# Mixture of experts behind attention: later experts' weights split by VectorE alone, one layer per block

## The chip, the cores and the metric

One core of a Trainium2 chip runs one program. The metric is device time in microseconds of one execution, the median of several.

## What is computed

One transformer layer on x[8, 512, 256] in float32: layer norm, attention with 16 query heads of width 16 and one shared key and value head, residual; then layer norm and a mixture of 8 experts, of which each token uses 2. The part that matters here, cut from the reference:

```python
xf = x.reshape(B * S, D)                      # 4096 tokens, D = 256
scores = xf @ Wr + br
_, top_idx = jax.lax.top_k(scores, K)         # K = 2 of E = 8
mask = jax.nn.one_hot(top_idx, E).sum(-2) > 0
router_weights = jax.nn.softmax(jnp.where(mask, scores, -jnp.inf), axis=-1)
h = jax.nn.gelu(jnp.einsum('td,edp->etp', xf, W1) + b1[:, None, :])   # 256 -> 1024
y = jnp.einsum('etp,epd->etd', h, W2) + b2[:, None, :]                # 1024 -> 256
out = jnp.einsum('te,etd->td', router_weights, y)
```

## The kernel before, in words

The attention stage goes over the eight sequences and also routes: it writes, for each expert, the list of its tokens to memory. Then a table is built (on VectorE, counted by the semaphore `table`) that cuts the lists into 71 blocks of at most 128 tokens of one expert, in the order of the experts, and the **expert stage** goes over these blocks. The function `blocks` unrolls it: blocks 0 and 1, then a loop of 11 rounds of six blocks, then the last three. The dynamic blocks learn their expert from a code word in `blocks_i`, which each engine that needs it loads into registers (`block_of`, line 371): the expert e of this block, the expert of the block before, the half of the weight buffer that e uses, and `new`, 1 in the first block of each of the experts 1 to 6.

Matmuls are exact enough in fp32r only if each operand is split in two: a high part (the value rounded by the copy into an fp32r tile) and a low part (the value less the high part). Three matmuls then stand for one (`PASSES`, line 1503). This holds for the tokens of a block (`xgT`), for the hidden activations (`hTs`) and for the **weights**: `raw` holds one expert's W1 and W2 as they come from memory (2048 columns each, 1 MB each), `W` holds the high and the low part of two experts, one per half of the buffer.

A block t runs so, engine by engine (each engine has its own queue, in the order of the code, and waits on semaphores):

- TensorE (`body`, line 1546): `hidden_T(t)`, eight transposes of the hidden rows `hs` into the banks T; `layer1(t+1)`, 12 matmuls of 512 columns into S (line 1515), which waits for the weights (`w_lo[0]`) and for the low part of xgT (`xg_lo`); `block_xT(t+2)`, two transposes of gathered rows into M; `layer2(t)`, 24 matmuls of 256 columns into PV or S2 (line 1537), which waits for `w_lo[1]` and for the low part of hTs (`h_lo`).
- ScalarE (line 741): two gelus per half of the hidden values (high part hTs, line 749, and the full value hG, line 750); `evac_h1(t+1)`, the copy of layer 1's second half from S to `hs` (line 734); `high_xgT(t+2)` (line 728).
- VectorE (line 1211): bias add into hT, two halves (line 1218, waits for the transposes); `rows_out(t-1)` (line 1202); the split of the next expert's layer 1 if `new`; the low part of hTs, two halves (line 1231, waits for the gelus); `weigh_rows(t-1)` (line 1208); `evac_h0(t+1)`, the copy of layer 1's first half (line 1184); `low_xgT(t+2)` (line 1190); the split of the next expert's layer 2 if `new`.
- GpSimd (line 592): the indirect gather of block t+3 (line 575); its part of the layer 1 split; the indirect scatter with add of block t-1 (line 587); its part of the layer 2 split.
- SP: the loads of the weights into `raw` (lines 480 to 483), each of which waits until the expert before it has been split (`w_lo`).

A **split** of one layer is, on VectorE, a copy of all 2048 columns from `raw` to the high part (line 1157) and the subtraction that gives the low part (`split_low`, line 377) for the last 768 columns; GpSimd subtracts the first 1280 (POOL_PART) once the copy is done. Both count up `w_lo`, two for each expert and layer.

## Time and profile before

| | us |
|---|---|
| median of 3 runs (1257.32 to 1261.06) | 1259.72 |
| span of the profiled execution | 1257.5 |
| busy: TensorE / VectorE / ScalarE / GpSimd | 1056.7 / 809.5 / 470.5 / 439.7 |
| the first matmul of the expert stage starts at | 712 |

The span is from the first to the last instruction of one execution. Busy times are sums over instructions; on an engine, an instruction is shown to start a little before the one before it has ended. In the timelines the last number in brackets is the idle time ahead of an instruction and what ended it.

### The profile page before, as it was taken

How to read it: one execution, taken by the hardware profiler on the slowest of the kernel's cores; microseconds unless marked ns; L12 is line 12 of the kernel's file. 1: busy time of each engine (PE TensorE's matmuls, PEld its weight loads, DVE VectorE, ACT ScalarE, POOL GpSimd, SP SyncE). 2: the span in 40 equal slices, each digit the busy share in tenths (PEclk: the TensorE clock that was granted, in tenths of full speed). 3: DMA queues.
4: the chain of work that ended last, by engine and by line, in shares of the span. 5: the costliest groups of instructions: out<-in, count | busy, mean ns of one | idle time of the engine just before them, and what ended most of it. 6: DMA issues, size and time to landing. Idle time of an engine off the chain costs nothing.

```text
span 1257.5 us, 24922 instructions
## 1 busy us (share of the span) xinstructions
PE 1056.7 (84%) x6849; PEld 817.8 (65%) x6903; DVE 809.5 (64%) x1734; ACT 470.5 (37%) x884; POOL 439.7 (35%) x420
## 2 busy tenths in 40 slices
PE   3779798797897978979883389898989898999995
PEld 1446565564655645556552279797979797988995
DVE  5967666675666766678325266767666666666663
ACT  1024434343343443434450134343434343443442
POOL 4120202204123041220222454646564646446442
PEclk9779989898898998989996599898989898999998
DMA  6230120211202112021001232323232323321221
GB/s 222 51 132 23 28 60 3 51 34 24 66 4 51 35 25 63 4 51 35 20 18 34 86 92 40 97 34 96 39 92 42 92 38 69 64 41 30 36 35 15
DMA packets 51417, 65.03 MB, mean 52 GB/s; under 512 B 10593, under 2 KB 40099, under 8 KB 51093
## 3 DMA queue, kind: packets, MB, share of 16 engines
q1 hardware_dynamic: 35364, 46.30, 12.2%
q0 software_dynamic: 15984, 17.86, 8.8%
q8 instruction: 38, 0.62, 0.2%
q14 instruction: 31, 0.25, 0.1%
HBM read 33.91 MB, written 18.02 MB: 41 GB/s over the span
## 4 chain that ended last, share of the span: by engine, by line
PE 61%; DVE 15%; issue 13%; POOL 6%; DMA 2%; ACT 2%; SPq 1%; DVEq 1%; ACTq 0%; POOLq 0%
PE S L1515 15%; PE PV L1537 9%; PE S L1537 8%; PE T L1256 5%; PE S L1316 4%; PE PV L1367 4%; DVE nmax L865 4%; PE T L1333 4%; POOL expert_lists L517 3%; PE M L1391 3%; PE M L1256 3%; POOL qraw L498 2%; PE T L1346 2%; DVE qraw L809 2%; DVE hTs L1231 2%
## 5 line engine op out<-in xcount | busy, mean ns | idle before, releaser
L657 ACT ACTIVATE prob<-T 128x512 f32<-128x512 f32 x320 | 188.9, 597 | 289.6 <-PE T L1333 288.6
L865 DVE TENSOR_REDUCE nmax<-S 128x1 f32<-128x384 f32 (+3 forms) x352 | 208.3, 636 | 82.2 <-PE S L1318 80.9
L1515 PE MATMUL S<-W,xgT 128*128 x852 | 217.2, 404 | 2.0 <-DVE xgT L1190 1.8
L1316 PE MATMUL S<-KS,Q 128*128 128x384 f32 (+3 forms) x512 | 166.3, 387 | 56.0 <-DVE nmax L865 33.9
L749 ACT ACTIVATE hTs<-hT 128x512 fp32r<-128x512 f32 x142 | 88.7, 624 | 299.6 <-DVE hT L1218 299.6
L1333 PE MATMUL T<-Q,K 128*128 128x384 f32 (+3 forms) x512 | 189.8, 440 | 9.2 <-DMA Q<-mT 9.2
L1218 DVE TENSOR_TENSOR hT<-T,biasT 128x512 f32<-128x512 f32 x142 | 91.5, 686 | 137.9 <-PE T L1256 137.9
L1515 PEld LDWEIGHTS S<-W,xgT 128*128 128x128 f32 x852 | 156.4, 190 | 36.2 <-issue 4.9
L587 POOL DMA_INDIRECT out<-yrow,slot_now x71 | 119.7, 1686 | 153.9 <-DVE yrow L1208 140.8
L1316 PEld LDWEIGHTS S<-KS,Q 128*128 128x128 f32 x512 | 104.6, 207 | 67.9 <-DVE nmax L865 41.4
L1537 PE MATMUL PV<-W,hTs 128*128 x864 | 123.5, 304 | 28.0 <-DVE hTs L1231 28.0
L1231 DVE TENSOR_TENSOR hTs<-hG,hTs 128x512 fp32r<-128x512 f32 x142 | 116.5, 824 | 40.9 <-ACT hG L750 40.9
L1537 PEld LDWEIGHTS PV<-W,hTs 128*128 128x128 f32 x864 | 116.4, 208 | 29.8 <-issue 29.7
L492 POOL TENSOR_TENSOR rstd<-veps,minus_half 128x4 f32<-128x4 f32 x16 | 16.4, 1026 | 314.9 <-DVE veps L781 314.9
L1318 PE MATMUL S<-cstb 128*128 128x128 bf16 x512 | 118.2, 238 | 0.0
L1537 PE MATMUL S<-W,hTs 128*128 x840 | 110.7, 289 | 4.3 <-DVE hTs L1231 4.3
L1333 PEld LDWEIGHTS T<-Q,K 128*128 128x128 f32 x512 | 102.6, 200 | 12.0 <-issue 3.6
L1537 PEld LDWEIGHTS S<-W,hTs 128*128 128x128 f32 x840 | 104.2, 192 | 5.0 <-issue 5.0
L1346 PE MATMUL T<-cstb 128*128 128x512 bf16 x267 | 105.2, 394 | 1.7 <-ACT prob L657 1.7
L517 POOL DMA_INDIRECT expert_lists<-entry,pos x64 | 65.1, 1016 | 111.6 <-DVE entry L992 94.5
L1367 PE MATMUL PV<-prob,V 128*32 128x512 f32 (+3 forms) x1024 | 91.3, 458 | 5.4 <-ACT oT L663 5.4
L575 POOL DMA_INDIRECT xg<-xn_rows,tok_now x71 | 72.4, 1020 | 59.5 <-POOL tok_now L572 57.8
(157 smaller groups left out, 1455.6 us busy)
## 6 DMA issues: line engine op xcount, KB each, us to landing
raw<-in_L_ffn_W SPq DMA_DIRECT2D x16, 1024.0 KB, 5.3
Q<-qhi SPq DMA_DIRECT2D x128, 64.0 KB, 2.0
xres<-in_L_attn_x SPq DMA_DIRECT2D x8, 512.0 KB, 4.6
Q<-qlo SPq DMA_DIRECT2D x64, 64.0 KB, 2.0
out<-xres SPq DMA_DIRECT2D x8, 512.0 KB, 2.9
xn_rows<-xh SPq DMA_DIRECT2D x8, 512.0 KB, 2.9
xg<-xn_rows,tok_now POOLq DMA_INDIRECT x71, 2.8
out<-yrow,slot_now POOLq DMA_INDIRECT x71
```

The lines of the kernel that those rows point to most:

```text
L517: pool.indirect_dma_start(out=list_dram[:, :], out_offset=bass.IndirectOffsetOnAxis(ap=pos[:, c, i:i + 1], axis=0), in_=entry[:, c, i, :], ...
L587: pool.indirect_dma_start(out=out_rows, out_offset=bass.IndirectOffsetOnAxis(ap=slot_now[par][:, 0:1], axis=0), in_=yrow[par][:, :], in_of ...
L657: act.activation(prob[:, k, :], TT[k % 2][:, :], ACT.Exp).then_inc(exps, 1)
L865: dve.tensor_reduce(nmax[:, qt, h:h + nh], S[n % 3][:, 0:nh * w].rearrange("p (h w) -> p h w", h=nh), AX.X, ALU.max, negate=True).then_inc ...
L1231: dve.tensor_tensor(hTs[1][:, part, :], hG[:, part, :], hTs[0][:, part, :].bitcast(F32), ALU.subtract).then_inc(h_lo, 1)
L1316: pe.matmul(S[n % 3][:, w * i:w * i + w], QQ[par][:, h // 2, P * qt:P * qt + P], KS[h % 2][:, 0:w], start=True, stop=True)
L1318: last = pe.matmul(S[n % 3][:, w * i + P * qt:w * i + w], identb, cstb[:, CB_S + 3 * P:CB_S + 4 * P], start=False, stop=True, skip_group_c ...
L1333: return pe.matmul(bank[:, at:at + w], KK[par][h % 2][:, P * kt:P * kt + P], QQ[par][:, h // 2, P * kt:T], start=False, stop=True, skip_gr ...
L1346: pe.matmul(bank[:, :], identb, mask, start=True, stop=True)
L1367: last = pe.matmul(PV[32 * j:32 * j + 32, P * kt:T], Va[par][:, kt, :], prob[:, slot, at:at + T - P * kt], start=(kt == 0), stop=(kt == 2) ...
L1515: last = pe.matmul(S[c][:, :], xgT[par][rows][:, P * k:P * k + P], Wf[:, bass.ds(2 * WE * half + WE * part + F * k + 512 * c, 512)], start ...
L1537: last = pe.matmul(Y[par][:, 0:D], hTs[rows][:, k, :], Wf[:, bass.ds(2 * WE * half + WE * part + HALF + D * k, D)], start=(k == 0 and n == ...
```

## The change

VectorE makes the whole low part of every expert's weights but the first (2048 columns in place of 768), GpSimd none of it. Layer 1 of the next expert is split in the first block of an expert, behind `weigh_rows` and ahead of `low_xgT`. Layer 2 is split one block later, as the last thing of the block, for which the code word gets a further bit, `new_before`, and the table one more operation. ScalarE copies both halves of layer 1 to `hs`; `evac_h0` goes from VectorE. The counts of `w_lo` follow: two for expert 0, one for each later one. In the loop GpSimd no longer reads the code word.

```diff
--- before.py
+++ after.py
@@ -65,7 +65,7 @@
 PREP = 15
 ROUTE = 32
 R_SCORES, R_MASKS, R_DIFF, R_RANK = 1, 20, 21, 25
-TABLE, ROWS_AT, IDS_AT = 30, 13, 22
+TABLE, ROWS_AT, IDS_AT = 31, 13, 23
 
 
 C_ID, C_MA, C_MB, C_SA, C_SB, C_REV, C_BASE, C_CNT, C_BLK, C_COL, C_IDS = (
@@ -371,8 +371,8 @@
         def block_of(eng, t):
 
 
-            code = eng.value_load(blocks_i[0:1, bass.ds(t, 1)], min_val=0, max_val=2 * E * E - 1)
-            return (code // 2) % E, code // (2 * E), (code // 2) % 2, code % 2
+            code = eng.value_load(blocks_i[0:1, bass.ds(t, 1)], min_val=0, max_val=4 * E * E - 1)
+            return (code // 2) % E, (code // (2 * E)) % E, (code // 2) % 2, code % 2, code // (2 * E * E)
 
         def split_low(eng, m, cols, half):
 
@@ -479,7 +479,7 @@
             steps(sp, prologue, step, lambda: store(B - 1))
             for e in range(1, E):
                 for m in range(2):
-                    sp.wait_ge(w_lo[m], 2 * e)
+                    sp.wait_ge(w_lo[m], e + 1)
                     weights(e, m)
             sp.wait_ge(added, 16 * MAX_BLOCKS)
 
@@ -592,22 +592,10 @@
             def body(t, par, following):
 
                 first = isinstance(t, int) and t == 0
-                if following and not first:
-                    e, _, half, new = block_of(pool, t)
                 if not (isinstance(t, int) and t + 3 >= MAX_BLOCKS):
                     gather(t + 3, 1 - par, True)
-                if first:
-                    split(0, 2, 1)
-                elif following:
-                    with pool.If(new):
-                        split(0, e + 2, 1 - half)
                 if not first:
                     scatter(t - 1, 1 - par)
-                if first:
-                    split(1, 2, 1)
-                elif following:
-                    with pool.If(new):
-                        split(1, e + 2, 1 - half)
 
             gather(0, 0, False)
             gather(1, 1, False)
@@ -727,15 +715,16 @@
                     act.wait_ge(f1_full, 2 * t - 2)
                 act.activation(xgT[par][0][:, :], M[0][:, 0:D], ACT.Copy).then_inc(xg_hi, 1)
 
-            def evac_h1(t):
-                act.wait_ge(f1_full, 2 * t + 2)
-                if not (isinstance(t, int) and t == 0):
-                    act.wait_ge(htr_full, 2 * t)
-                act.activation(hs[:, 512:1024], S[1][:, :], ACT.Copy).then_inc(hs1, 1)
+            def evac_h(t):
+                for c in range(2):
+                    act.wait_ge(f1_full, 2 * t + c + 1)
+                    if c == 0 and not (isinstance(t, int) and t == 0):
+                        act.wait_ge(htr_full, 2 * t)
+                    act.activation(hs[:, 512 * c:512 * c + 512], S[c][:, :], ACT.Copy).then_inc((hs0, hs1)[c], 1)
 
             act.wait_ge(table, TABLE)
             high_xgT(0, 0)
-            evac_h1(0)
+            evac_h(0)
             high_xgT(1, 1)
 
             def body(t, par, following):
@@ -749,7 +738,7 @@
                     act.activation(hTs[0][:, 4 * c:4 * c + 4, :], half, ACT.Gelu_apprx_tanh).then_inc(h_hi, 1)
                     act.activation(hG[:, 4 * c:4 * c + 4, :], half, ACT.Gelu_apprx_tanh).then_inc(gelu_s, 1)
                 if following:
-                    evac_h1(t + 1)
+                    evac_h(t + 1)
                 if following == 2:
                     high_xgT(t + 2, par)
 
@@ -1149,39 +1138,37 @@
             dve.scalar_tensor_tensor(out=code_f[:, 1:MAX_BLOCKS], in0=blk_f[:, 0:MAX_BLOCKS - 1], scalar=2.0 * E,
                                      in1=code_f[:, 1:MAX_BLOCKS], op0=ALU.mult, op1=ALU.add).then_inc(table, 1)
             did(19)
+            dve.scalar_tensor_tensor(out=code_f[:, 1:MAX_BLOCKS], in0=next_f[:, 0:MAX_BLOCKS - 1],
+                                     scalar=2.0 * E * E, in1=code_f[:, 1:MAX_BLOCKS],
+                                     op0=ALU.mult, op1=ALU.add).then_inc(table, 1)
+            did(20)
             dve.tensor_copy(blocks_i[:, :], code_f[:, :]).then_inc(table, 1)
 
-            def split(m, count, half):
+            def split(m, count, half, cols):
 
                 dve.wait_ge(raw_in[m], 16 * count)
                 dve.tensor_copy(Wf[:, bass.ds(2 * WE * half + HALF * m, HALF)], raw[:, HALF * m:HALF * m + HALF])\
                    .then_inc(w_hi[m], 1)
                 dve.wait_ge(w_hi[m], count)
-                split_low(dve, m, VECTOR_COLS, half).then_inc(w_lo[m], 1)
+                split_low(dve, m, cols, half).then_inc(w_lo[m], 1)
 
             dve.wait_ge(exps, GROUPS * T_BANKS * B)
-            split(0, 1, 0)
-            split(1, 1, 0)
+            split(0, 1, 0, VECTOR_COLS)
+            split(1, 1, 0, VECTOR_COLS)
             dve.wait_ge(rows_in, 16)
             dve.tensor_copy(ids_f[:, 0, :], ids_r[:, :, 0]).then_inc(table, 1)
             dve.tensor_copy(ids_f[:, 1, :], ids_r[:, :, 1].bitcast(F32)).then_inc(table, 1)
             dve.wait_ge(slots_full, 1)
             dve.tensor_copy(sl_f[:, :], M[1][:, 0:MAX_BLOCKS]).then_inc(table, 1)
             dve.tensor_copy(slot_gate[:, :], M[1][:, MAX_BLOCKS:2 * MAX_BLOCKS]).then_inc(table, 1)
-            for n, final in ((23, slots), (27, slot_tok)):
+            for n, final in ((24, slots), (28, slot_tok)):
                 did(n)
                 dve.tensor_scalar(sl_g[:, :], sl_f[:, :], float(N), -float(N), ALU.is_ge, ALU.mult).then_inc(table, 1)
-                did(n + 2 if n == 23 else n + 1)
+                did(n + 2 if n == 24 else n + 1)
                 dve.tensor_tensor(sl_f[:, :], sl_f[:, :], sl_g[:, :], ALU.add).then_inc(table, 1)
-                did(n + 3 if n == 23 else n + 2)
+                did(n + 3 if n == 24 else n + 2)
                 dve.tensor_copy(final[:, :], sl_f[:, :]).then_inc(table, 1)
             did(TABLE)
-
-            def evac_h0(t):
-                dve.wait_ge(f1_full, 2 * t + 1)
-                if not (isinstance(t, int) and t == 0):
-                    dve.wait_ge(htr_full, 2 * t)
-                dve.tensor_copy(hs[:, 0:512], S[0][:, :]).then_inc(hs0, 1)
 
             def low_xgT(t, par):
                 dve.wait_ge(xg_hi, t + 1)
@@ -1191,7 +1178,6 @@
                                   ALU.subtract).then_inc(xg_lo, 1)
 
             low_xgT(0, 0)
-            evac_h0(0)
             low_xgT(1, 1)
 
             def rows_out(t, par, e):
@@ -1210,7 +1196,8 @@
 
             def body(t, par, following):
                 first = isinstance(t, int) and t == 0
-                e, e_before, half, new = block_of(dve, t)
+                second = isinstance(t, int) and t == 1
+                e, e_before, half, new, new_before = block_of(dve, t)
                 for c in range(2):
                     dve.wait_ge(htr_full, 2 * t + c + 1)
                     if not first:
@@ -1220,11 +1207,6 @@
                                       ALU.add).then_inc(z_s, 1)
                 if not first:
                     rows_out(t - 1, 1 - par, e_before)
-                if first:
-                    split(0, 2, 1)
-                elif following:
-                    with dve.If(new):
-                        split(0, e + 2, 1 - half)
                 for c in range(2):
                     dve.wait_ge(gelu_s, 2 * t + c + 1)
                     part = slice(4 * c, 4 * c + 4)
@@ -1232,15 +1214,18 @@
                                       ALU.subtract).then_inc(h_lo, 1)
                 if not first:
                     weigh_rows(t - 1, 1 - par)
-                if following:
-                    evac_h0(t + 1)
+                if first:
+                    split(0, 2, 1, slice(0, HALF))
+                elif following:
+                    with dve.If(new):
+                        split(0, e + 2, 1 - half, slice(0, HALF))
                 if following == 2:
                     low_xgT(t + 2, par)
-                if first:
-                    split(1, 2, 1)
-                elif following:
-                    with dve.If(new):
-                        split(1, e + 2, 1 - half)
+                if second:
+                    split(1, 2, 1, slice(0, HALF))
+                elif not first:
+                    with dve.If(new_before):
+                        split(1, e_before + 2, (e_before + 1) % 2, slice(0, HALF))
                 if not following:
                     rows_out(t, par, e)
                     weigh_rows(t, par)
@@ -1504,8 +1489,8 @@
 
             def layer1(t, par):
 
-                e, _, half, _ = block_of(pe, t)
-                pe.wait_ge(w_lo[0], 2 * e + 2)
+                e, _, half, _, _ = block_of(pe, t)
+                pe.wait_ge(w_lo[0], e + 2)
                 pe.wait_ge(xg_lo, t + 1)
                 for c in range(2):
                     if not (isinstance(t, int) and t == 0):
@@ -1526,8 +1511,8 @@
 
             def layer2(t, par):
 
-                e, _, half, _ = block_of(pe, t)
-                pe.wait_ge(w_lo[1], 2 * e + 2)
+                e, _, half, _, _ = block_of(pe, t)
+                pe.wait_ge(w_lo[1], e + 2)
                 if not (isinstance(t, int) and t < 2):
                     pe.wait_ge(y_s, t - 1)
                 for k in range(KF):
```

## Rows read from the trace of the kernel before

**Rows 1.** The page: busy time, share of the span, and instructions of each engine.

```profile
PE 1056.7 (84%) x6849; PEld 817.8 (65%) x6903; DVE 809.5 (64%) x1734; ACT 470.5 (37%) x884; POOL 439.7 (35%) x420
```

**Rows 2.** The chain of waits from 797 us on: start, duration, what.

```profile
840.53 0.87 PE T L1256 x8
...
844.42 2.85 PE PV L1537 x24
847.26 0.87 PE T L1256 x8
...
851.93 3.37 DVE hTs L1231
855.49 5.39 PE S L1537 x24
860.88 0.87 PE T L1256 x8
...
1233.56 0.87 PE T L1256 x8
```

**Rows 3.** Windows: PE, PEld, DVE, ACT, POOL busy, granted clock, DMA share, GB/s.

```profile
847.00:861.00 14.00, 9.66 (x52) 8.84 (x51) 10.99 (x12) 3.07 (x6) 9.88 (x7) 0.76 0.38 97
861.00:915.00 54.00, 53.97 (x369) 49.18 (x368) 33.60 (x64) 24.55 (x48) 27.76 (x33) 1.00 0.28 56
```

**Rows 4.** The chain of waits from 640 to 800 us: the transposes of block 1.

```profile
732.24 0.87 PE T L1256 x8
```

**Rows 5.** TensorE's timeline: layer 2 of block 0, then of block 9, and block 10.

```profile
727.70 4.55 PE L1537 MATMUL PV<-W,hTs 128*128 x24 [4.09 <-DVE hTs L1231]
...
790.13 3.10 PE L1537 MATMUL S<-W,hTs 128*128 x24
793.07 1.03 PE L1256 MATMUL T<-cst,hs 128*128 128x128 f32 x8
793.86 3.02 PE L1515 MATMUL S<-W,xgT 128*128 x12
```

**Rows 6.** VectorE's timeline: an ordinary block (9), then an expert's first block (10).

```profile
787.21 1.29 DVE L1218 TENSOR_TENSOR hT<-T,biasT 128x512 f32<-128x512 f32 x2 [2.25 <-PE T L1256]
...
789.12 0.69 DVE L1231 TENSOR_TENSOR hTs<-hG,hTs 128x512 fp32r<-128x512 f32 x1 [0.29 <-ACT hG L750]
...
791.03 0.68 DVE L1184 COPY hs<-S 128x512 f32<-128x512 f32 x1
791.63 0.41 DVE L1190 TENSOR_TENSOR xgT<-M,xgT 128x256 fp32r<-128x256 f32 x1
...
795.49 1.29 DVE L1157 CAST W<-raw 128x2048 f32 x1
796.99 0.96 DVE L381 TENSOR_TENSOR W<-raw,W 128x768 f32 x1 [0.21 <-DVE W L1157]
797.87 3.97 DVE L1231 TENSOR_TENSOR hTs<-hG,hTs 128x512 fp32r<-128x512 f32 x2
...
804.35 0.96 DVE L381 TENSOR_TENSOR W<-raw,W 128x768 f32 x1 [0.19 <-DVE W L1157]
```

**Rows 7.** GpSimd's timeline in block 10.

```profile
797.23 3.45 POOL L381 TENSOR_TENSOR W<-raw,W 128x1280 f32 x1 [1.48 <-DVE W L1157]
...
803.08 2.56 POOL L587 DMA_INDIRECT out<-yrow,slot_now  x1 [1.80 <-DVE yrow L1208]
```

**Rows 8.** ScalarE's timeline in block 9.

```profile
790.69 0.38 ACT L728 ACTIVATE xgT<-M 128x256 fp32r<-128x256 f32 x1
```

**Rows 9.** Attention stage: two of TensorE's waits in its timeline, then windows behind each.

```profile
254.33 0.38 PE L1316 MATMUL S<-KS,Q 128*128 128x256 f32 x1 [1.43 <-DVE nmax L865]
...
320.00 0.45 PE L1316 MATMUL S<-KS,Q 128*128 128x384 f32 x1 [1.77 <-DVE nmax L865]
...
256.00:259.00 3.00, 3.00 (x30) 1.70 (x28) 3.00 (x9) 1.69 (x4) 0.00 (x0) 1.00 0.01 3
...
322.00:325.00 3.00, 3.00 (x9) 2.20 (x9) 0.56 (x1) 0.60 (x1) 0.00 (x0) 0.54 0.40 96
```

## The prediction

> **What bounds the kernel now.** I read the page first, then the chain of waits through the expert blocks, then each engine's timeline in one ordinary block and in one block that begins a new expert. TensorE is busy 84% of the span and VectorE 64% [rows 1]. The change touches nothing before the expert blocks except one small operation on the block table, so only the last 530 us matter. In the chain an ordinary block is TensorE from end to end: the eight transposes of the hidden rows start at 840.53 and those of the next block at 847.26, so a block lasts 6.73 to 6.74 us, with no wait in it. The next one, the first block of an expert, goes from 847.26 to 860.88, 13.62 us [rows 2]. In it layer 2 waits for a subtraction of VectorE (hTs, line 1231) that took 3.37 us, and then runs 5.39 us instead of the 2.85 us of other blocks. So an expert's first block costs 6.9 us over its share: about 4.3 us of waiting and 2.5 us of slow TensorE. The windows say why it is slow: mean granted clock 0.76 in that stretch, 1.00 in the next [rows 3]; TensorE had been idle just before the clock fell to its lower level (1.2 GHz), and it worked through before it came back to 2.4 GHz.
>
> Cross-check: the transposes of block 1 start at 732.24 [rows 4] and those of block 69 at 1233.56 [rows 2], 501.3 us for 68 blocks. At 6.74 us these are 458.3; 43.0 are over. Six experts begin in between with a split (experts 1 to 6, 6 x 6.9 = 41); the last 2 us lie at the loop's back edges. Block 0 splits too, and is outside this sum: there layer 2 waited 4.09 us and ran 4.55 us [rows 5], 4.1 + 1.7 = 5.8 us over. So the splits cost 41 + 5.8 = 47 us of the span, and that is all this change can win.
>
> **Why VectorE is late there.** The subtraction of line 1231 takes 0.69 us elsewhere [rows 6]. At 797.87 it takes most of 3.97 us for two of them, and GpSimd's part of the split (line 381, 3.45 us) had started at 797.23 and ended at 800.68; VectorE's subtraction ended 0.6 us after that [rows 6, 7]. It stood still until GpSimd was done. The Trainium skill (SBUF — State Buffer, "Who interferes with whom") names this: a VectorE instruction with two SBUF inputs shares a read port with a GpSimd instruction that reads SBUF, and whoever starts first keeps it to the end. The trace agrees in these two rows.
>
> **Part 1, GpSimd splits nothing after expert 0.** This removes the 3.4 us stop and, with it, the fall of the clock: the whole 47 us. GpSimd's queue also loses the two splits that stood ahead of its scatter and the next gather, and its own reading of the block code.
>
> **Part 2, VectorE takes the other 1280 columns.** Its subtraction of 768 columns takes 0.96 us, of 512 columns 0.69 [rows 6]. The step is 0.265 us per 256 columns, so 2048 columns take 0.96 + 5 x 0.265 = 2.29 us. Copy start to subtraction start is 1.50 us (795.49 to 796.99). So one layer is 1.5 + 2.2 = 3.7 us of VectorE from start to start (an instruction is followed 0.09 us before its shown end).
>
> **Part 3, where it stands.** I count from the start of the transposes, 786.34 (793.07 less 6.73). TensorE: layer 1 of the next block at +0.79 (793.86 in the block after), layer 2 at +3.79 (790.13) [rows 5]. VectorE: bias add +0.87, first hTs +2.78 to +3.47, the copy behind the weighing +4.69, small operand's low part (xgT, line 1190) +5.29, free at about +5.7 until +7.60, the next bias add [rows 6]. So 1.9 us are free and a layer needs 3.7: both splits stick out, once each. Layer 2 starts 0.32 us after the first hTs ends, so there is little slack.
> - First block of an expert. Layer 1's split starts behind the weighing at +4.70; subtraction +6.2; xgT at +8.4, ending +8.8. Layer 1 of the block after next needs xgT and would start at +7.52; with 0.3 us from xgT to the matmul it starts at +9.1. Stall: 1.6 us. The bias add follows at +8.7 instead of +7.6, its hTs ends +11.3, before layer 2 can start (+12.1): nothing more is lost.
> - The block after it. The bias add was at +8.7, so xgT comes 4.42 us behind (787.21 to 791.63), at +13.1; layer 2's split starts +13.45, its subtraction +14.95, and the next bias add +17.15. TensorE's transposes of that block start at +9.1 + 2.93 + 3.01 = +15.0, which would have had the bias add at +15.9. Layer 2 is ready 2.6 + 0.2 us behind the bias add (first hTs end, then 0.2 us to the matmul), +19.95, against +15.0 + 3.8 = +18.8. Stall: 1.1 us.
> - Sum per expert 2.7 us in place of 6.9; six of them save 25. Block 0 and block 1 have the same pair, the first a little shorter as no registers are computed (1.3 + 0.8 = 2.1) in place of 5.8: 3.7 us. Together 28.9 us.
> The largest term is the length of the wide subtraction; 0.4 us more or less on it moves the result by 14 x 0.4 = 5.6 us, since each of 14 splits sticks out.
>
> **Part 4, ScalarE copies both halves of layer 1.** VectorE's hs copy (0.6 us from start to start, 791.03 to 791.63) goes, and ScalarE's xgT copy, now at 790.69 [rows 8], comes 0.5 to 0.6 us later, +4.9. VectorE's xgT then starts at about +5.3, where it is now. The hidden rows are needed by the transposes at +6.73 and are there by +5.0. Nothing, in an ordinary block; the cover is TensorE's own 6.74 us, 1.7 us of it still free at this place.
>
> **Part 5, what queues behind.** Behind VectorE's split stand xgT and the bias add (counted). GpSimd's scatter falls on the split now: in one place of the trace before it did, and it took 2.56 us [rows 7] beside a copy and a subtraction of VectorE. The subtraction there (804.35) took its ordinary 0.96 us [rows 6]. So VectorE isn't held by a scatter, and the scatter is 1 us late, or up to 3.7 us if the whole split shuts it out. The next gather then starts 4 us late at worst, at about +12.6, and its rows are needed at about +18.7: covered, with 3 us to spare. The queue on SP loads the next expert's two halves behind the two splits, with some 50 us to the next expert. One more table operation falls into the wait for the expert lists.
>
> **Rivals.**
> A. The clock still falls. In the attention stage a TensorE wait of 1.43 us left the clock at 1.00 and one of 1.77 us was followed by 0.54 [rows 9]. My stalls are 1.6 and 1.1 us, with full work on both sides, so the first lies between. Each fall costs what it costs now, 2.3 to 2.5 us. If half of the seven first stalls do it: +8 us, 1239. If all seven: +17 us, 1248.
> B. Slower. VectorE's wide subtraction has to wait for GpSimd's scatter (from +5.7 for 1.6 us, so 1.2 us of wait), as its hTs waited for GpSimd's subtraction now. Stalls become 2.8 and 2.3 us, both beyond 1.77, and the clock falls 14 times: 14 x (1.2 + 2.4) = 50 us on 1231, 1281. It decides from 0.4 us of such a wait on, with every stall then lowering the clock. Against it speaks the 0.96 us of the subtraction beside the scatter [rows 6, 7]. The Trainium skill's port rule (same section) would allow it, if a scatter counts as an instruction that reads SBUF; by that rule the time is this 1281.
> C. The splits hide wholly, since an unseen slack takes them: 47 us saved, 1213. The 0.32 us between hTs and layer 2 speak against it. Half of the stalls hidden gives 1221.
> D. Nothing changes: GpSimd isn't what holds hTs, and the wide split costs what it saves, about 1259. The match of the two ends (800.68, 801.2) speaks against it.
>
> **How the numbers follow.** The profiled execution spans 1257.5 us; the median of the runs is 1259.7, 2.2 us more. 1257.5 - 28.9 = 1228.6, plus 2.2: 1231. The forecast's own range, from the length of the subtraction and of the handovers, is 1224 to 1238. Chances: forecast 0.67, A 0.18, C 0.09, B 0.04, D 0.02. A range of 1222 to 1245 leaves out the far parts of B, C and A. 0.3% (3.8 us) is about what a measurement of this kernel can tell from no change: faster 0.92, same 0.03, slower 0.05.
>
> **What would show it.** The hTs subtraction is back to 0.69 us in all 142 cases. The low-part subtraction of 2048 columns takes 2.3 us, GpSimd has only two splits left, the transposes are 6.74 us apart except for two blocks per expert (about 8.3 and 7.8 us). TensorE waits for xgT in one and for hTs in the other. The granted clock stays 1.00 from block 1 on; a clock under 1.00 behind a stall means A. A subtraction well over 2.3 us means B.

## The result, and the profile after

| | before | after |
|---|---|---|
| median of 4 runs, us | 1260.39 | 1228.10 |
| range, us | 1257.32 to 1262.54 | 1224.71 to 1232.27 |
| span of the profiled execution, us | 1257.5 | 1222.9 |
| expert stage (first matmul of layer 1 to the end), us | 543.5 | 514.6 |

The ratio is 0.975 (95% interval 0.973 to 0.977): 32 us faster, where 29 were forecast. The expert stage, which is all that the change touches beside the table, is 543.5 us (from 713.99 to 1257.5) before and 514.6 us (from 708.32 to 1222.9) after: 28.9 us. The other 5.7 us of this profiled execution lie ahead of it, in the attention stage, whose code the change leaves alone. Experiment 8 gives them back.

The page of the kernel after, its first part, against [rows 1]; then the line for the subtraction hTs, first from the page of the kernel before (L1231) and then from that of the kernel after (L1213):

```profile
PE 1040.7 (85%) x6902; PEld 803.2 (66%) x6903; DVE 772.8 (63%) x1664; ACT 497.5 (41%) x955; POOL 408.2 (33%) x405
```

```profile
L1231 DVE TENSOR_TENSOR hTs<-hG,hTs 128x512 fp32r<-128x512 f32 x142 | 116.5, 824 | 40.9 <-ACT hG L750 40.9
```

```profile
L1213 DVE TENSOR_TENSOR hTs<-hG,hTs 128x512 fp32r<-128x512 f32 x142 | 98.3, 693 | 45.7 <-ACT hG L739 45.7
```

VectorE's busy time fell by 37 us, though its subtractions of weights are longer: 18 us are its standing still in hTs (116.5 us of busy time before, 98.3 us now), and its 71 copies to hs are ScalarE's. The mean of hTs is 693 ns, the time of one that nothing holds.

VectorE, TensorE and GpSimd in an expert's first block (54) and the block behind it, in the timeline of the kernel after; it answers to [rows 5, 6, 7]:

```profile
1094.82 1.03 PE L1241 MATMUL T<-cst,hs 128*128 128x128 f32 x8
...
1099.52 1.22 DVE L1150 CAST W<-raw 128x2048 f32 x1
...
1100.90 2.37 DVE L381 TENSOR_TENSOR W<-raw,W 128x2048 f32 x1 [0.16 <-DVE W L1150]
...
1101.54 1.03 PE L1241 MATMUL T<-cst,hs 128*128 128x128 f32 x8
1101.65 1.66 POOL L572 COPY tok_now<-slot_tok 128x1 int32 x1
1103.19 0.41 DVE L1177 TENSOR_TENSOR xgT<-M,xgT 128x256 fp32r<-128x256 f32 x1
...
1108.35 1.23 DVE L1150 CAST W<-raw 128x2048 f32 x1
...
1109.72 1.60 POOL L587 DMA_INDIRECT out<-yrow,slot_now  x1 [4.38 <-issue]
1109.73 2.31 DVE L381 TENSOR_TENSOR W<-raw,W 128x2048 f32 x1 [0.16 <-DVE W L1150]
1109.74 1.03 PE L1241 MATMUL T<-cst,hs 128*128 128x128 f32 x8
...
1117.73 1.03 PE L1241 MATMUL T<-cst,hs 128*128 128x128 f32 x8
1117.84 0.76 POOL L572 COPY tok_now<-slot_tok 128x1 int32 x1
```

The copy (line 1150) starts at 1099.52, 4.70 us behind the transposes at 1094.82, as worked out; the subtraction of 2048 columns takes 2.37 and 2.31 us; xgT (line 1177) comes at 1103.19, when TensorE has been through with the transposes (1101.54 and 1.03) for 0.6 us. The transposes of the four blocks start at 1094.82, 1101.54, 1109.74 and 1117.73: 6.72, 8.20 and 7.99 us. Each split makes itself felt in the interval behind it: the two are 1.47 and 1.26 us over 6.73, together 2.73. (The waits below show 1.2 and 1.0 us of it as idle. The ends of matmuls are modelled, so starts are the better measure.)

TensorE's waits in blocks 3 to 69, first before and then after (engine, line, waited for: us in total, times, longest):

```profile
PE PV L1537 <- DVE hTs L1231: 21.2, 5, 4.4
PE S L1537 <- DVE hTs L1231: 4.3, 1, 4.3
```

```profile
PE S L1500 <- DVE xgT L1177: 6.7, 6, 1.2
PE PV L1522 <- DVE hTs L1213: 4.9, 5, 1.0
PE S L1522 <- DVE hTs L1213: 1.0, 1, 1.0
```

Six waits of 4.1 to 4.4 us have become twelve of 1.0 to 1.2 us. The window (columns as in [rows 3]) over one of the six pairs shows a granted clock of 1.00, where it was 0.76 before:

```profile
784.00:807.00 23.00, 20.83 (x141) 18.65 (x140) 17.83 (x25) 10.40 (x21) 12.89 (x14) 1.00 0.42 121
```

### The profile page after: what moved, and what is told of

It reads as the page before. It is cut to its first block, busy times and chain, and to the rows that moved or that the text cites. A ratio compares the mean times of both kernels' runs of the same rounds, so it can differ in the third digit from the quotient of the medians.

```text
span 1222.9 us, 24430 instructions
## 1 busy us (share of the span) xinstructions
PE 1040.7 (85%) x6902; PEld 803.2 (66%) x6903; DVE 772.8 (63%) x1664; ACT 497.5 (41%) x955; POOL 408.2 (33%) x405
## 4 chain that ended last, share of the span: by engine, by line
PE 54%; DVE 16%; issue 15%; POOL 6%; DMA 4%; ACT 3%; DVEq 1%; SPq 1%; POOLq 0%; ACTq 0%
PE S L1500 12%; PE PV L1522 7%; PE S L1522 7%; PE S L1301 4%; DVE nmax L854 4%; PE PV L1352 4%; PE T L1241 4%; PE T L1331 3%; POOL expert_lists L517 3%; PE T L1318 3%; PE M L1376 2%; POOL qraw L498 2%; PE M L1241 2%; DVE qraw L798 2%; DMA out<-yrow,slot_now 2%
## 5 line engine op out<-in xcount | busy, mean ns | idle before, releaser
L587 POOL DMA_INDIRECT out<-yrow,slot_now x71 | 114.8, 1616 | 167.8 <-DVE yrow L1194 157.3
L1331 PE MATMUL T<-cstb 128*128 128x512 bf16 x320 | 126.6, 396 | 11.0 <-DMA Q<-mT 9.3
L1213 DVE TENSOR_TENSOR hTs<-hG,hTs 128x512 fp32r<-128x512 f32 x142 | 98.3, 693 | 45.7 <-ACT hG L739 45.7
L1522 PE MATMUL PV<-W,hTs 128*128 x864 | 113.4, 288 | 8.2 <-DVE hTs L1213 8.2
L1522 PEld LDWEIGHTS PV<-W,hTs 128*128 128x128 f32 x864 | 106.5, 191 | 10.2 <-issue 10.1
```

What stands on the lines that cost most here:

```text
L587: pool.indirect_dma_start(out=out_rows, out_offset=bass.IndirectOffsetOnAxis(ap=slot_now[par][:, 0:1], axis=0), in_=yrow[par][:, :], in_of ...
L1213: dve.tensor_tensor(hTs[1][:, part, :], hG[:, part, :], hTs[0][:, part, :].bitcast(F32), ALU.subtract).then_inc(h_lo, 1)
L1331: pe.matmul(bank[:, :], identb, mask, start=True, stop=True)
L1522: last = pe.matmul(Y[par][:, 0:D], hTs[rows][:, k, :], Wf[:, bass.ds(2 * WE * half + WE * part + HALF + D * k, D)], start=(k == 0 and n == ...
```

## The experiments

Each is timed against the kernel before on the same chip. The diffs are cut: the counts of `w_lo` that go with an edit, and indices that shift, are left out. The expert stage is read from the profiled execution of each, from the first matmul of layer 1 to the end. It is the sharper number, as the attention stage moves by 7 us from run to run (it ends between 707.1 and 714.1 us).

| run | median, us | ratio (95%) | expert stage, us |
|---|---|---|---|
| before | 1260 | 1 | 543.5 |
| 1 no GpSimd share, old places | 1228.3 | 0.976 (0.972 to 0.981) | 513.9 |
| 2 VectorE does all, old places | 1243.7 | 0.989 (0.985 to 0.992) | 527.8 |
| 3 both layers in one block | 1253.9 | 0.996 (0.993 to 0.998) | 535.5 |
| 4 768 columns only, new places | 1219.1 | 0.969 (0.965 to 0.972) | 503.4 |
| 5 hs copy back on VectorE | 1235.8 | 0.981 (0.977 to 0.986) | 520.7 |
| 6 shared again, new places | 1238.4 | 0.983 (0.979 to 0.988) | 523.2 |
| 7 ScalarE copies the high part | 1214.4 | 0.963 (0.958 to 0.968) | 498.4 |
| 8 the changed kernel again | 1229.6 | 0.975 (0.970 to 0.980) | 515.2 |
| 9 half of GpSimd's share | 1245.8 | 0.985 (0.979 to 0.992) | 533.2 |
| 10 as 6, scatter first | 1236.9 | 0.982 (0.980 to 0.984) | 524.9 |

My theory: GpSimd's subtraction stops VectorE's next instruction with two inputs in SBUF, and the long wait of TensorE that follows lowers its clock; what is left after the change is VectorE's own time beyond its free 1.9 us. The rivals are a VectorE that is late by its own work alone, and stalls that have nothing to do with the width.

**1. GpSimd's share left out.** (VectorE splits expert 1 whole, in block 0; not shown.)

```diff
--- before
+++ 1
-                if first:
-                    split(0, 2, 1)
-                elif following:
-                    with pool.If(new):
-                        split(0, e + 2, 1 - half)
                 if not first:
                     scatter(t - 1, 1 - par)
-                if first:
-                    split(1, 2, 1)
-                elif following:
-                    with pool.If(new):
-                        split(1, e + 2, 1 - half)
```

> The kernel before, with GpSimd's share of the splits of experts 2 to 7 left out (those 1280 columns of the low part are not made; VectorE still makes its 768, in the old places; expert 1 is split whole by VectorE). My theory: of the 6.9 us that an expert's first block was over, GpSimd's hold of VectorE's hTs subtraction is 2.4 us of waiting and, through its length, the 2.5 us of slow TensorE; VectorE's own copy and subtraction ahead of hTs are the other 1.9 us. So the subtraction of line 1231 takes 0.69 us everywhere, the first blocks are about 2.0 us over, and the time is 1230 us if the clock holds at stalls of 1.9 us (up to 1244 if it falls). Rival (GpSimd has no part in it, VectorE is just late): the first blocks stay 6.9 us over, 1259.

Measured: 1228.3 us, expert stage 513.9. TensorE's and VectorE's timelines in the same first block (54):

```profile
1097.68 1.04 PE L1244 MATMUL T<-cst,hs 128*128 128x128 f32 x8
...
1103.35 3.13 PE L1525 MATMUL PV<-W,hTs 128*128 x24 [1.63 <-DVE hTs L1219]
1106.31 1.04 PE L1244 MATMUL T<-cst,hs 128*128 128x128 f32 x8
```

```profile
1102.46 1.29 DVE L1219 TENSOR_TENSOR hTs<-hG,hTs 128x512 fp32r<-128x512 f32 x2
```

Two hTs take 1.29 us, as in any other block, and the block is 8.63 us (1097.68 to 1106.31), 1.9 over, with layer 2 at full speed (3.13 us). Of the 6.9 us, then, 5.0 hang on GpSimd's part and 1.9 on VectorE's own work ahead of hTs. The rival, a VectorE late by its own work alone, is out.

**9. Half of GpSimd's share.** The same question with a dose.

```diff
--- before
+++ 9
-            def split(m, count, half):
+            def split(m, count, half, cols=slice(0, POOL_PART // 2)):
                 pool.wait_ge(w_hi[m], count)
-                split_low(pool, m, POOL_COLS, half).then_inc(w_lo[m], 1)
+                split_low(pool, m, cols, half).then_inc(w_lo[m], 1)
...
-            split(0, 1, 0)
+            split(0, 1, 0, POOL_COLS)
```

(Experts 0 and 1 keep GpSimd's whole share, so block 0 is as before.)

> The kernel before, with GpSimd's subtraction for experts 2 to 7 cut from 1280 to 640 columns (the other 640 columns of the low part are not made). If VectorE's hTs subtraction stands still until GpSimd's subtraction ends, it shortens with it one for one: GpSimd ends 1.4 us earlier, hTs takes 1.97 us in place of 3.37, layer 2 waits 2.95 us in place of 4.33. 6 x 1.4 = 8.4 us saved with the clock still falling each time: 1251; waits of 2.9 us left the clock up in some places of the last runs, so down to 1244. Rival (the stop is a fixed cost of two engines meeting): hTs stays at 3.37 us, 1260.

Measured: 1245.8 us (four runs, 1231.0 to 1246.8), expert stage 533.2, 10.3 us less. Timeline of GpSimd, VectorE and TensorE in block 10:

```profile
796.24 2.11 POOL L381 TENSOR_TENSOR W<-raw,W 128x640 f32 x1 [1.48 <-DVE W L1157]
...
796.87 2.62 DVE L1231 TENSOR_TENSOR hTs<-hG,hTs 128x512 fp32r<-128x512 f32 x2
...
799.09 2.20 PE L1537 MATMUL PV<-W,hTs 128*128 x9 [2.99 <-DVE hTs L1231]
```

GpSimd's instruction takes 2.11 us in place of 3.45 [rows 7], 1.34 less, and two hTs take 2.62 us in place of 3.97 [rows 6], 1.35 less. Layer 2 waits 2.99 us in place of 4.3. The hold goes one for one with GpSimd's instruction, between these two lengths; so it isn't a fixed cost.

**2. VectorE does all, in the old places.**

```diff
--- before
+++ 2 (with GpSimd's part removed as in 1)
-            def split(m, count, half):
+            def split(m, count, half, cols=slice(0, HALF)):
...
-                split_low(dve, m, VECTOR_COLS, half).then_inc(w_lo[m], 1)
+                split_low(dve, m, cols, half).then_inc(w_lo[m], 1)
```

(Expert 0 keeps VECTOR_COLS, as GpSimd still has a share there.)

> The kernel before, with all 2048 columns subtracted by VectorE but in the old places (layer 1 ahead of hTs, layer 2 at the end of the same block), ScalarE as before. If moving the split behind the block's own work matters: hTs comes 3.3 us late, a stall of 3.2 us in layer 2 with the clock falling, then 0 to 1.3 us: 5.3 us for each of seven experts in place of 6.9 (before) and 2.7 (after): 1250 us. Rival (only the removal of GpSimd matters, the place doesn't): 1228 like the changed kernel.

Measured: 1243.7 us, stage 527.8: 15.7 us less than before, and not the 1228 us of a place that doesn't matter. I had looked for 1250: the wait of layer 2 is 2.6 to 2.9 us and not 3.2, and only three of the six lowered the clock. TensorE's waits in blocks 3 to 69 (the second line has three further waits, of 0.8 to 0.9 us, for the split of layer 2):

```profile
PE PV L1525 <- DVE hTs L1219: 14.0, 5, 2.9
PE S L1525 <- DVE hTs L1219: 5.5, 4, 2.9
```

Against the changed kernel the stage is 13.2 us longer. That is what the places and ScalarE's copy bring together.

**5. The hs copy back on VectorE.**

```diff
--- after
+++ 5
                     weigh_rows(t - 1, 1 - par)
+                if following:
+                    evac_h0(t + 1)
                 if first:
                     split(0, 2, 1, slice(0, HALF))
```

(ScalarE copies the second half alone again; not shown.)

> The changed kernel with part 4 undone: VectorE copies the first half of layer 1 to hs again, ahead of the split. Theory: 0.6 us more ahead of the split of layer 1, so its stall goes from 1.46 to 2.05 us, seven times: +4, 1232; the split of layer 2 has 0.5 us of idle ahead of xgT to take it, so nothing there. A stall of 2.05 us lies beyond the 1.77 us after which the attention stage once shows a fallen clock: if the clock falls, 1240 to 1249. Rival (that part brings nothing): 1228.

Measured: 1235.8 us, stage 520.7, 6.1 us over the changed kernel. TensorE's waits for xgT go from 1.0 to 1.2 us up to 1.5 to 1.9 us, the expected 0.6 each, 4 us over seven places. In one of them the clock fell:

```profile
970.80 4.31 PE L1509 MATMUL S<-W,xgT 128*128 x12 [1.87 <-DVE xgT L1183]
```

This layer 1 took 4.31 us in place of 3.06. If the two effects simply add, some 6 of the 13.2 us above belong to ScalarE's copy and 7 to the places; the copy was not tried alone in the old places, so this division is worked out and not shown.

**3. Both layers in one block.**

```diff
--- after
+++ 3
-                if second:
-                    split(1, 2, 1, slice(0, HALF))
-                elif not first:
-                    with dve.If(new_before):
-                        split(1, e_before + 2, (e_before + 1) % 2, slice(0, HALF))
+                if first:
+                    split(1, 2, 1, slice(0, HALF))
+                elif following:
+                    with dve.If(new):
+                        split(1, e + 2, 1 - half, slice(0, HALF))
```

> The changed kernel, with both layers split in the expert's first block (layer 1 ahead of xgT, layer 2 behind it). The next bias add then comes at +12.45 in place of +8.7 us: stalls of 1.5 us (layer 1) and 3.1 us (layer 2) in place of 1.5 and 1.2. With the clock holding, 1228 + 7 x 1.9 = 1241; with the clock falling at each 3.1 us stall, 1228 + 7 x 4.3 = 1258, which I expect. Rival (VectorE has room for both): 1228.

Measured: 1253.9 us (1246 to 1258), stage 535.5. TensorE's waits in blocks 3 to 69:

```profile
PE S L1522 <- DVE hTs L1213: 14.2, 5, 2.8
PE S L1500 <- DVE xgT L1177: 6.7, 6, 1.2
PE PV L1522 <- DVE hTs L1213: 2.8, 1, 2.8
```

The waits for xgT stay at 1.2 us, those of layer 2 are 2.8 us in place of 1.0. The clock fell after five of seven (block 0 with them), so the time lies between my two figures and near the upper one. One layer per block is worth 21 us of the 29 in the expert stage, and 26 of 32 by the medians: the profiled execution took 1246.8 us, one of the two fastest of ten. Without it the change would have brought 6 us of 1260.

**4. A narrower subtraction.**

```diff
--- after
+++ 4
-                        split(0, e + 2, 1 - half, slice(0, HALF))
+                        split(0, e + 2, 1 - half, VECTOR_COLS)
...
-                        split(1, e_before + 2, (e_before + 1) % 2, slice(0, HALF))
+                        split(1, e_before + 2, (e_before + 1) % 2, VECTOR_COLS)
```

> The changed kernel, with VectorE's subtraction for experts 2 to 7 cut to 768 columns; the other 1280 columns of the low part are not made. Each of 12 splits is 1.33 us shorter. Theory (VectorE's length beyond its 1.9 us of free time sets the stalls, one for one): stalls of 1.46 and 1.23 us shrink to 0.1 and 0, 15 us saved: 1213. Rival (the stalls come from the handovers or the loads and not from VectorE's length): within 3 us of 1228.

Measured: 1219.1 us, stage 503.4, 11.2 us less and not 15. TensorE's waits in blocks 3 to 69:

```profile
PE PV L1522 <- DVE hTs L1213: 1.6, 5, 0.4
PE S L1522 <- DVE hTs L1213: 0.3, 1, 0.3
```

The waits for xgT are gone; six of 0.2 to 0.4 us remain for hTs, where I had none. I had taken the second split's stall to end at zero, but its copy still starts behind xgT, at +5.7 to +5.9 us, and the subtraction of 768 columns ends at +8.1 to +8.4, half a microsecond past the time when the bias add is due (+7.6 to +7.8). The stalls do come from VectorE's length.

**6. Shared again, in the new places.** This was to be a better version.

```diff
--- after
+++ 6
+                if first:
+                    split(0, 2, 1)
+                elif following:
+                    with pool.If(new):
+                        split(0, e + 2, 1 - half)
+                if second:
+                    split(1, 2, 1)
+                elif not first:
+                    with pool.If(new_before):
+                        split(1, e_before + 2, (e_before + 1) % 2)
                 if not first:
                     scatter(t - 1, 1 - par)
```

(VectorE's splits take `VECTOR_COLS` again; not shown.)

> The changed kernel's places and blocks, but the subtraction shared again as before the change (VectorE 768 columns, GpSimd 1280, ahead of its scatter). Theory (GpSimd's subtraction stops VectorE's next instruction with two inputs in SBUF until it ends, and no other): in the block of layer 1 GpSimd runs from +6.4 to +9.9 us, the next hTs would start at +9.5: 0.2 us of stall; in the block of layer 2 it runs 1 us later: a stall of 1.2 us. 1.4 us per expert in place of 2.7: 1219. Rival (sharing with GpSimd costs 6.9 us wherever it stands): 1258. Rival (no lock): 1212.

Measured: 1238.4 us, stage 523.2, where I had 1219. Timeline around the two splits, that of layer 1 in block 10 and that of layer 2 in block 11:

```profile
788.99 3.52 POOL L381 TENSOR_TENSOR W<-raw,W 128x1280 f32 x1 [3.70 <-DVE W L1163]
...
792.43 0.69 DVE L1226 TENSOR_TENSOR hTs<-hG,hTs 128x512 fp32r<-128x512 f32 x1 [0.29 <-ACT hG L752]
...
794.10 2.50 POOL L587 DMA_INDIRECT out<-yrow,slot_now  x1 [0.94 <-issue]
...
797.66 1.02 POOL L575 DMA_INDIRECT xg<-xn_rows,tok_now  x1 [0.85 <-POOL tok_now L572]
...
798.68 2.95 POOL L381 TENSOR_TENSOR W<-raw,W 128x1280 f32 x1
...
800.48 0.44 PE L1254 MATMUL M<-cst,xg 128*128 128x128 f32 x2 [0.38 <-DMA xg<-xn_rows,tok_now]
...
802.39 4.51 PE L1535 MATMUL PV<-W,hTs 128*128 x24 [1.48 <-DVE hTs L1226]
```

In the first block the theory holds: GpSimd's subtraction ends at 792.51 and hTs, due at 792.43, isn't held. In the second everything on GpSimd is late: the scatter stood behind the subtraction (794.10), the gather behind the scatter (797.66), the second subtraction behind the gather (798.68). It holds hTs until 801.6 and more, and layer 2 waits 1.48 us. The gathered rows are late too (0.38 us just ahead of it). The clock fell in five of the six experts, and layer 2 took 4.51 us here; in the sixth the rows weren't late, and a wait of 1.48 us alone left it up. I had not expected the clock to fall at waits of 1.5 us.

**10. Scatter first.** The same with GpSimd's part behind the scatter.

```diff
--- 6
+++ 10
                     gather(t + 3, 1 - par, True)
+                if not first:
+                    scatter(t - 1, 1 - par)
                 if first:
                     split(0, 2, 1)
...
-                if not first:
-                    scatter(t - 1, 1 - par)
```

> The shared and late split of e6_shared_late, with GpSimd's part behind its scatter and not ahead of it. There the scatter stood behind the subtraction, the next gather behind the scatter, and so the rows came late (0.4 us) and the second subtraction began late; five of six waits of 1.5 us then lowered the clock. Theory (the order of GpSimd's queue is at fault): no waits for gathered rows, hTs held until +10.2 us in both blocks: stalls of 0.6 and 0.9 us, the clock stays up; expert stage 510 us in place of 523.2, time 1225. Rival (the hold alone, wherever GpSimd's part stands, lowers the clock): 1235 to 1240.

Measured: 1236.9 us, stage 524.9: as slow. No wait for gathered rows is left. Timeline in blocks 10 and 11:

```profile
792.86 3.52 POOL L381 TENSOR_TENSOR W<-raw,W 128x1280 f32 x1
...
795.82 1.73 DVE L1226 TENSOR_TENSOR hTs<-hG,hTs 128x512 fp32r<-128x512 f32 x2 [0.29 <-ACT hG L752]
...
797.14 3.16 PE L1535 MATMUL S<-W,hTs 128*128 x24 [0.25 <-DVE hTs L1226]
...
800.13 1.04 PE L1254 MATMUL T<-cst,hs 128*128 128x128 f32 x8
800.88 1.66 POOL L587 DMA_INDIRECT out<-yrow,slot_now  x1 [0.93 <-issue]
...
802.01 3.50 POOL L381 TENSOR_TENSOR W<-raw,W 128x1280 f32 x1
...
806.27 4.64 PE L1535 MATMUL PV<-W,hTs 128*128 x24 [2.10 <-DVE hTs L1226]
```

In the first block GpSimd's subtraction ends at 796.38 and holds hTs (795.82) until then; layer 2 waits 0.25 us. In the second the copy and the scatter (800.88) come first, GpSimd's subtraction ends at 805.51, and layer 2 waits 2.10 us where I had 0.9: I had not counted the 0.9 us between GpSimd's instructions, nor that VectorE's copy holds them up (GpSimd's small copy ahead of the scatter, from 798.86, took 1.09 us and ended with VectorE's copy, at 799.9). The hold ends 5.4 us behind the transposes (800.13) here and 5.3 us behind them in experiment 6 (801.63, transposes at 796.29). So the queue's order explains the late rows and not the hold: GpSimd has a gather, a scatter and 3.5 us of subtraction to do in 6.7 us, and the subtraction meets hTs in either order.

**7. ScalarE copies the high part.** Meant to beat both.

```diff
--- after
+++ 7
+            def high(m, count, half):
+                act.wait_ge(raw_in[m], 16 * count)
+                act.activation(Wf[:, bass.ds(2 * WE * half + HALF * m, HALF)], raw[:, HALF * m:HALF * m + HALF],
+                               ACT.Copy).then_inc(w_hi[m], 1)
...
+                if following and not first:
+                    with act.If(new):
+                        high(0, e + 2, 1 - half)
+                if second:
+                    high(1, 2, 1)
+                elif not first:
+                    with act.If(new_before):
+                        high(1, e_before + 2, (e_before + 1) % 2)
                 for c in range(2):
                     act.wait_ge(z_s, 2 * t + c + 1)
...
+                        low(0, e + 2, 1 - half)
+                if second:
+                    low(1, 2, 1)
+                elif not first:
+                    with dve.If(new_before):
+                        low(1, e_before + 2, (e_before + 1) % 2)
                 if following == 2:
                     low_xgT(t + 2, par)
```

(`low` is `split` without the copy and stands in its place; layer 2's now comes ahead of `low_xgT`, and block 0 has ScalarE's copy behind its gelus.)

> The changed kernel, with the copy to the high part given to ScalarE, at the start of its block, where it is idle for 3 us; VectorE keeps the subtraction alone, both ahead of xgT. VectorE's part shrinks from 3.7 to 2.2 us, against 1.9 us of free time and some slack: stalls of 0.1 us in place of 1.46 and 1.23. ScalarE's copy of 2048 columns should take 1.95 us (from 0.60 us for 512 and 0.38 for 256). 1228 - 7 x 2.5 = 1211. Rival (ScalarE's copy delays its gelus): 1 to 2 us per split lost again, 1225 to 1240.

Measured: 1214.4 us (1210 to 1216), stage 498.4, 15 us under the changed kernel beside it on the same chip (1226 to 1231). Timeline in blocks 10 and 11:

```profile
786.59 1.92 ACT L732 ACTIVATE W<-raw 128x2048 f32 x1 [0.37 <-issue]
...
787.92 1.03 PE L1265 MATMUL T<-cst,hs 128*128 128x128 f32 x8
...
789.52 0.63 ACT L755 ACTIVATE hTs<-hT 128x512 fp32r<-128x512 f32 x1 [1.01 <-DVE hT L1229]
...
792.62 2.28 DVE L381 TENSOR_TENSOR W<-raw,W 128x2048 f32 x1
...
794.65 1.04 PE L1265 MATMUL T<-cst,hs 128*128 128x128 f32 x8
794.83 0.42 DVE L1201 TENSOR_TENSOR xgT<-M,xgT 128x256 fp32r<-128x256 f32 x1
...
801.39 1.03 PE L1265 MATMUL T<-cst,hs 128*128 128x128 f32 x8
```

ScalarE's copy takes 1.92 us, ends at 788.5 and its gelus start at 789.52, when the bias add releases them. The subtraction (792.62) leaves xgT at 794.83, and the transposes start at 787.92, 794.65, 801.39: 6.73 and 6.74 us, as in a block without a split. TensorE has no wait at all from block 3 to block 69. This version beats both kernels.

**8. The changed kernel again.**

> The changed kernel itself, as it was timed, beside the others on one chip: 1228 us. The spread of the earlier runs (1225 to 1232) should show up in the attention stage alone, in how long the granted clock is at its lower level; the expert stage from its first layer 1 to the end should again be 514.6 us.

Measured: 1229.6 us, stage 515.2, span 1229.2. Windows over the first 700 us, of the kernel before, of the profiled execution of the changed kernel, and of this run:

```profile
0.00:700.00 700.00, 555.42 (x3581) 363.39 (x3635) 460.93 (x1128) 251.42 (x457) 149.87 (x120) 0.91 0.16 46
```

```profile
0.00:700.00 700.00, 551.08 (x3634) 361.75 (x3635) 461.40 (x1130) 251.34 (x457) 155.72 (x121) 0.92 0.17 47
```

```profile
0.00:700.00 700.00, 556.60 (x3581) 364.31 (x3635) 460.89 (x1129) 251.61 (x457) 150.05 (x119) 0.91 0.16 46
```

This run's expert stage starts at 714.0 us, as before's does, with a mean granted clock of 0.91; the earlier one started it at 708.3, with 0.92. The same program gives both, so the 5.7 us are the attention stage's own and no effect of the change. Over the twelve traces the clock is at its lower level for 126 to 147 us of the first 700, and the expert stage starts at 707.1 to 714.1 us: earliest in the trace with the least of it (experiment 6), within 1 us of the latest in the one with the most (experiment 7).

## Why the prediction was right

- **The bound and the size of the prize.** 47 us in seven places. Experiment 7 takes nearly all of it: 543.5 - 498.4 = 45.1 us. The 6.9 us per first block were read from one of the six; by the starts of the transposes they are 5.9 to 6.9, 40.2 us in all, with another 0.8 us in the blocks behind three of them, so the 41 of the sum stands.
- **Part 1, GpSimd's hold.** Shown by 1 and 9. The prediction gave it the whole of the 6.9 us; it is 5.0, as VectorE's own copy and subtraction ahead of hTs cost 1.9 us even when nothing holds it. That did no harm to the sum, which counted the new stalls afresh.
- **Part 2, the width.** 2.29 us worked out, 2.29 to 2.38 measured.
- **Part 3, the two stalls.** 1.6 and 1.1 us forecast, 1.47 and 1.26 measured by starts in block 54 and behind; 2.7 against 2.73 there, and 15.9 us over the six experts where the sum had 16.2. Blocks 0 to 2: the saving was to be 3.7 us; their transposes went from 27.0 us (718.58 to 745.58) to 23.45 us (712.77 to 736.22), 3.55 us. Over three blocks of 6.73 us that is 6.8 us before and 3.3 after, where the prediction had 5.8 and 2.1: both terms were a microsecond short, and only their difference was right.
- **Part 4, ScalarE's copy.** Nothing in an ordinary block, as said. I priced it at nothing, and it has a price that the sum didn't name: without it each layer 1 split would stick out by 0.6 us more (experiment 5: 6 us, of which 4 are the longer waits and the rest, for the most part, the one fall of the clock). The +4.70 us at which the sum starts the split had it in already.
- **Part 5, the queues.** VectorE's subtraction isn't held by a scatter (2.31 us beside one at 1109.73). In this kernel 70 of the 71 scatters took their 1.6 to 1.7 us; the one above started late (1109.72, once the copy of 1108.35 was over), and one, in block 1, took 2.66 us beside VectorE's copy. The copy of the token numbers beside the subtraction took 1.3 to 2.4 us in place of 0.76, so the next gather came up to 1.6 us late, well under my bound of 4.
- **The rivals.** A: the clock never fell after one of the twelve stalls, and stayed at 1.00 from block 1 up to layer 2 of the last block; it lay close, as experiment 5's one fall at 1.87 us shows. B: excluded by the row above. C is what experiment 7 reaches with other means. D: excluded by 1.
- **The sum.** 28.9 us forecast, 28.9 us (28.3 in experiment 8) in the expert stage. That they agree so closely is partly luck: the two stalls miss by 0.13 and 0.16 us, in opposite directions, and the errors in block 0 cancel. The medians differ by 32. The 3 us beyond the expert stage may be the attention stage, which moves by more than that from run to run and for which the prediction had no term; but the unprofiled executions don't show their stages, and experiment 8's medians differ by 32 as well, so this is not shown.

## What to carry to other kernels

Before work is shared between VectorE and GpSimd, look at what VectorE does next: here a VectorE subtraction with two inputs in SBUF stood still until GpSimd's own subtraction was done, and 2.7 us of that on the critical path cost 5 once TensorE's clock had fallen too. Measure the free time of each engine in one period of the steady loop and cut side work into pieces that fit it; here one layer per block, and the copy and the subtraction on two engines, each in its own gap. A piece that is put on GpSimd's queue also delays the transfers that stand behind it.

## What the runs showed of the hardware that I had not expected

The clock's fall is not a matter of 4 us waits. The waits of the six experts' blocks (seven, with block 0, in experiment 3), and how many of them lowered the clock:

| TensorE's wait, us | clock fell | trace |
|---|---|---|
| 1.0 to 1.2 | 0 of 12 | after |
| 1.4 to 1.6 | 0 of 6 | experiment 1 |
| 1.5 to 1.9 | 1 of 6 | experiment 5 |
| 0.2 to 0.4, and 1.4 to 1.5 behind it, 2 us apart | 5 of 5 | experiment 6 |
| 1.5 alone | 0 of 1 | experiment 6 |
| 2.1 | 3 of 5 | experiment 10 |
| 3.1 | 1 of 1 | experiment 10 |
| 2.6 to 2.9 | 3 of 6 | experiment 2 |
| 2.7 to 3.0 | 5 of 6 | experiment 9 |
| 2.8 | 5 of 7 | experiment 3 |
| 4.1 to 4.4 | 6 of 6 | before |
| 2.7, layer 2 of the last block | 9 of 12 | all twelve (it stayed up in before, experiments 4 and 5) |

So in experiment 6 two waits that lie close together did what the longer of them alone did not, and in the middle range equal waits of one run end either way. A fall mostly cost 1.2 to 1.6 us (layer 2 took 4.3 to 4.7 us in place of 3.1). In five of the six places of the kernel before, and once each in experiments 9 and 10 (waits of 3.0 and 3.1 us), the clock stayed down longer: layer 2 took 5.1 to 5.5 us, 2.0 to 2.4 more. Why a particular wait lowers the clock and its neighbour doesn't, these runs leave open.

The other point is that the hold goes the other way too: in the kernel after, a GpSimd copy of one number per partition took 1.66 us beside VectorE's subtraction (1101.65) in place of 0.76 us, and ended with it, at 1103.3. The Trainium skill (SBUF — State Buffer, "Who interferes with whom") has the same lock for this direction: whichever of the two started first keeps the port. The trace agrees, with 0.9 us more here. In five of the six splits of layer 2 this copy took 2.36 us; it is shown to start 0.04 us ahead of the subtraction there, too close to say which came first. GpSimd's scatter was held as well where VectorE's subtraction had been running for 1.0 us (experiment 7): it took 2.7 us in place of 1.6, six times out of six. No wide subtraction of VectorE was held by a scatter, as rival B would need: all took 2.3 to 2.4 us.
